# Eleven of sixteen states split, dt*x formed in state 9, and the first C rows of each pass spread into the convolution's banks

## The chip, the cores and the metric

One Trainium2 chip, all eight of its cores. Every core runs the same program on its own data (a batch of the input and one half of the queries), without talking to the others. The metric is the device time of the slowest core, in microseconds. The engines of a core are named as in the profile: PE is TensorE, DVE VectorE, ACT ScalarE, POOL GpSimd, SP the engine that issues the DMAs.

## The reference

Two passes of a selective-scan block (the first over all four batches, the second over the core's own), then an attention and a mixture of experts. The change touches only the two passes:

```
xn = leaky_relu(batchnorm(x));  u = xn as tokens;  un = layernorm(u)          # C = 128 channels
xm, z = split(un @ W_in)                                                      # E = 256 each
xm = silu(causal_conv(xm, 4 taps) + conv_b)
dbl = xm @ W_xp                                                               # R = 8, N = 16
dt = softplus(dbl[:R] @ W_dt + b_dt);  B = dbl[R:R+N];  C = dbl[R+N:]
h[n] = exp(dt * A[n]) * h[n] + dt * B[n] * xm        # for each of N = 16 states, along the tokens
y = sum over n of C[n] * h[n] + Dp * xm
out = u + (y * silu(z)) @ W_out
```

## The kernel before

The tokens are cut into tiles of 512 (CH). The first pass (stage 0) has 32 tiles, the second (stage 1) has 8. The 256 channels lie as two halves of 128 partitions. Within a tile the work runs over the 16 states n, and each engine has its own hand-written loop over t and n (the function `ssm` in each engine's block). Engines meet only through semaphores. What else a tile needs stands at fixed states of that loop, by the tables `PE_AT`, `ACT_AT`, `DVE_AT`, `POOL_AT` (lines 31 to 35).

For one state of one tile:

- ACT forms the decays exp(dt*A[n]) ahead of time, three states early (`LEAD`), into the ring `work` (line 603).
- DVE multiplies dt*x by the row of B (`inputs`), then scans both halves (`scans`, line 730), writing into `work`.
- POOL multiplies the two scanned halves by the row of C (`read_out`, line 828) into the ring `hc` of three slots.
- PE adds `hc` into `psum_y` by an identity matrix (`gather`, line 436), two states late (`LATE`).

A state in the table `SPLIT` is done otherwise. Its input for the second half is formed by POOL, two states early (`split_input`, line 818, into `up`). DVE forms only the first half (line 707, 512 columns in place of the 1024 of line 711). ACT puts the second half's decay into the bank `psum_u[1]`, which the missing input left free (`decay_in_bank`, line 609). That exp waits until every scan of the state before is done, and DVE's second scan (line 726) waits for it. `SPLIT` had ten states, 0, 2, 5, 7, 10 and 13 were whole.

Also in the loop: POOL forms dt*x of the next tile in state 10 (`step_x`, line 226) and the normalised rows of the tile after it in state 11 (`scale_rows`, line 216). ACT's `normed` (line 536) waits for `scale_rows` and stands in state 12, behind `decay_in_bank` of state 12. PE's convolution of that tile (line 380) waits for `normed`; it stands in four parts ahead of `gather` 11, 12, 13 and 14, in the places for states 13, 14, 15 and 0 of the next tile. `gather` 15 follows. DVE's `gated` (line 747) stands behind state 1 of the next tile, and waits until all 16 gathers of the tile before are done; PE's `skip` of the next tile then waits for `gated`. DVE's `residual` stands behind state 9, `statistics` (first pass only) behind state 10.

At the start of a pass the rows of the first two states go a shorter way than over DRAM: PE spreads four rows over the partitions (`spread_row`, line 411), rows 0 and 1 into `psum_u`, rows 2 and 3 both into `psum_y[0]`, so that the fourth has to wait until DVE has copied the third (`take_rows`, line 740). ACT's order there is decays of state 0, `place_dtx`, decays of states 1 and 2, then `carry` and `normed` of the second tile, whose convolution waits for `normed`.

Of the kernel before, what the change touches and what calls it, by code (L numbers as in the profile page):

```python
# [21 lines left out]

BC_GROUP, BC_SLOTS, BC_COPIES = 2, 4, 16
LEAD = 3
SPLIT = (1, 3, 4, 6, 8, 9, 11, 12, 14, 15)
UP_SLOTS, UP_LEAD = 3, 2

OPEN = 1
# [3 lines left out]
PE_AT = dict(gate=(2, 2), skip=2, dbl=4, step=(5, 5), finish=8, centre=8, var=9, conv=((13, 14), (15, 16)))  # L32
ACT_AT = dict(silu=1, rows=4, softplus=6, centred=8, rstd=10, normed=12, affine=14, kept=3)
DVE_AT = dict(gated=1, residual=9, statistics=10)
POOL_AT = dict(scale_rows=11, step_x=10)
LATE = 2


# [2 lines left out]
def hybrid_kernel(nc, x, bn_gamma, bn_beta, ln_gamma, ln_beta, W_in, conv_w, conv_b, W_xp, W_dt, b_dt, A_log, Dp,  # L41
# [30 lines left out]
    with ExitStack() as ctx:  # L72
# [117 lines left out]
            return psum_u[h] if t in FIRST else prep[h]  # L190

        def spread_bank(r):
            return psum_u[r] if r < HALVES else psum_y[0]

        def bc_loaded(g):

# [69 lines left out]
        with nc.Block() as block:  # L266
# [78 lines left out]
            def _(pe):  # L345
# [24 lines left out]
                def conv(t, h, taps):  # L370

                    if 0 in taps:
                        pe.wait_ge(S["normed_ready"], OPEN + t + 1)
                        if t in SECOND:
                            pe.wait_ge(S[f"xm_ready{h}"], OPEN + t)
                        elif h:
                            pe.wait_ge(S["dt_ready1"], OPEN + t)
                            pe.wait_ge(S["resid_done"], OPEN + max(t - 2, 0))
                    for k in taps:
                        last = mm(prep[h][:, :], w_cv[:, k, h * P:(h + 1) * P], un[:, t % 2, k:k + CH],  # L380
                                  start=k == 0, stop=k == TAPS - 1)
                    if TAPS - 1 in taps:
                        last.then_inc(S[f"conv_ready{h}"], 1)
# [20 lines left out]
                def spread_row(t, r):  # L404

                    pe.wait_ge(S["rows_ready"], OPEN + t + 1)
                    if r < HALVES:
                        pe.wait_ge(S[f"zs_ready{r}"], OPEN + t + 1)
                    elif r > HALVES:
                        pe.wait_ge(S["bc_loaded0"], OPEN + 16 * (t * BC_GROUPS // BC_SLOTS) + 4 * r)  # L410
                    mm(spread_bank(r)[:, :], ident[0:ROWS, r:r + 1].to_broadcast([ROWS, P]), xp_rows[:, :],
                       start=True, stop=True).then_inc(S["row_spread"], 1)

# [83 lines left out]
            def _(act):  # L497
# [156 lines left out]
                for s in range(STAGES):  # L654
# [25 lines left out]
                    rstd(t0 + 1)  # L680
                    decays(t0, 0)
                    place_dtx(t0)
                    for n in range(1, LEAD):
                        decays(t0, n)
                    carry(t0 + 1, 1)
                    normed(t0 + 1)
                    for q in range(COUNT[s]):
                        ssm(s, q)
                    for g in range((N - AT["kept"] + GROUP - 1) // GROUP, N // GROUP):
# [764 lines left out]
```

## Time and profile before

| | us |
|---|---|
| two runs, median | 2794.02 (2784.51 and 2803.53) |
| the profiled execution | 2803.34 |
| its span on the slowest core (core 3) | 2801.5 |
| spans of the eight cores | 2758.1 to 2801.5 |
| busy on core 3: PE, DVE, POOL, ACT | 2522.5, 2467.1, 2128.2, 1640.0 |

The two passes fill the time from about 70 to about 2415 us of the span; what follows (attention and experts) is not touched. Within the passes DVE is the busiest engine in elements, but the eight cores, which run the same program, differ by 43 us, and they differ in the TensorE clock that was granted. So the profile is read tile by tile: the period from one `gated` to the next on DVE, and how much of it DVE sat idle.

### The profile page before, as it was taken

The page shows a single profiled execution, that of the slowest core. Times are in us where ns is not written, and L with a number is a line of the kernel's source. Part 1 is how long each engine was busy: PE and PEld are TensorE (multiplying, and loading weights), DVE is VectorE, ACT ScalarE, POOL GpSimd, SP SyncE. Part 2 cuts the span into 40 slices and gives each one's busy share as a digit, 9 for nine tenths or more (in the row PEclk, how much of TensorE's full clock was granted, in tenths as well). Part 3 has the DMA queues.
Part 4 walks back from the last instruction along what each step waited for, and adds up shares of the span by engine and source line. Part 5 has one row for each costly group of instructions (what it writes and reads, how often), then busy time and mean ns, then how long its engine had stood idle before and what let it go on. Part 6 is the DMA issues. An engine that isn't in the chain of part 4 may idle for free. (4 is left out here: it accounts for less than half of the span.)

```text
span 2801.5 us, 22085 instructions; the slowest of 8 cores (2758.1 to 2801.5 us)
## 1 busy us (share of the span) xinstructions
PE 2522.5 (90%) x5105; PEld 1004.8 (36%) x5105; DVE 2467.1 (88%) x2550; ACT 1640.0 (59%) x2699; POOL 2128.2 (76%) x1136
## 2 busy tenths in 40 slices
PE   3889988998899889998999899966889988899998
PEld 1333333333333333333333333322333333344432
DVE  3899999999999999999999999994999999657765
ACT  3666666666666656666666656644666664366651
POOL 0899998999989998999989998993899999600000
PEclk9997899779977997799779987997987897899999
DMA  5767777677767767677767777663777676100000
GB/s 154 175 160 169 167 165 165 155 175 166 165 157 168 171 165 166 152 181 163 165 152 177 167 162 166 158 160 67 194 169 172 154 177 162 29 1 0 0 1 15
DMA packets 83922, 391.19 MB, mean 140 GB/s; under 512 B 18488, under 2 KB 21200, under 8 KB 42448
## 3 DMA queue, kind: packets, MB, share of 16 engines
q1 hardware_dynamic: 83792, 389.79, 59.6%
q8 instruction: 41, 0.67, 0.1%
q14 instruction: 89, 0.73, 0.1%
HBM read 346.77 MB, written 42.99 MB: 139 GB/s over the span
## 5 line engine op out<-in xcount | busy, mean ns | idle before, releaser
L828 POOL TENSOR_TENSOR hc<-work,bc_ring 128x1024 f32<-128x1024 f32 x640 | 1504.1, 2356 | 185.3 <-DVE work L730 120.1
L436 PE MATMUL y_banks<-hc,ident 128*128 128x512 f32 x2560 | 1383.9, 682 | 163.9 <-POOL hc L828 163.6
L730 DVE TENSOR_TENSOR_SCAN work<-work,kept,u_banks 128x512 f32<-128x512 f32 x770 | 962.9, 1273 | 19.9
L436 PEld LDWEIGHTS y_banks<-hc,ident 128*128 128x128 f32 x2560 | 530.4, 214 | 964.5 <-issue 647.6
L609 ACT ACTIVATE u_banks<-dt_s,A_s 128x512 f32<-128x512 f32 x400 | 276.5, 691 | 690.7 <-DVE work L730 490.3
L603 ACT ACTIVATE work<-dt_s,A_s 128x512 f32<-128x512 f32 x880 | 601.7, 711 | 0.9
L818 POOL TENSOR_TENSOR up<-dtx,bc_ring 128x512 f32<-128x512 f32 x400 | 508.8, 1272 | 4.9 <-DVE bc_ring L740 4.9
L726 DVE TENSOR_TENSOR_SCAN work<-u_banks,kept,up 128x512 f32<-128x512 f32 x350 | 440.3, 1258 | 0.0
L380 PE MATMUL prep_banks<-un,w_cv 128*128 128x512 f32 x640 | 348.0, 675 | 12.7 <-ACT un L536 12.1
L711 DVE TENSOR_TENSOR u_banks<-dtx_banks,bc_ring 128x1024 f32<-128x1024 f32 x240 | 295.4, 1231 | 9.7
L707 DVE TENSOR_TENSOR u_banks<-dtx_banks,bc_ring 128x512 f32<-128x512 f32 x400 | 270.1, 675 | 0.0
L380 PEld LDWEIGHTS prep_banks<-un,w_cv 128*128 128x128 f32 x640 | 138.0, 219 | 209.9 <-issue 183.3
L1220 ACT ACTIVATE e<-t0s,nk 128x512 f32<-128x512 f32 x128 | 92.0, 722 | 94.6 <-DVE t0s L1280 93.5
L730 DVE TENSOR_TENSOR_SCAN work<-work,cols,u_banks 128x512 f32<-128x512 f32 x110 | 137.6, 1273 | 2.8
L216 POOL TENSOR_TENSOR ln<-ln 128x512 f32<-128x512 f32 x38 | 48.3, 1271 | 106.9 <-ACT ln L530 106.9
L747 DVE TENSOR_TENSOR yg<-zs,y_banks 128x512 f32<-128x512 f32 x80 | 51.2, 681 | 73.1 <-PE y_banks L436 73.1
L1153 PE MATMUL y_banks<-QTs,KTs 128*128 128x512 f32 x176 | 91.9, 608 | 10.1 <-DVE t0s L1280 9.2
L552 ACT ACTIVATE zs<-prep_banks 128x512 f32<-128x512 f32 x76 | 45.4, 598 | 84.2 <-PE prep_banks L367 84.2
L429 PE MATMUL y_banks<-xm,D_diag 128*128 128x512 f32 x160 | 86.8, 671 | 6.8 <-DVE yg L747 6.8
L1280 DVE TENSOR_TENSOR t0s<-y_banks,nq 128x512 f32<-128x512 f32 x88 | 60.3, 689 | 35.4 <-PE y_banks L1153 35.3
L367 PE MATMUL prep_banks<-un,w_z 128*128 128x512 f32 x152 | 81.2, 660 | 10.4 <-ACT xm L545 10.4
L226 POOL TENSOR_TENSOR dtx<-dt_s,xm 128x1024 f32<-128x1024 f32 x38 | 89.4, 2353 | 0.0
(210 smaller groups left out, 2118.9 us busy)
## 6 DMA issues: line engine op xcount, KB each, us to landing
bc_ring<-bc_rows_dram SPq DMA_DIRECT2D x318, 1024.0 KB, 7.3
bc_rows_dram<-xp_rows SPq DMA_DIRECT2D x40, 1024.0 KB, 13.4
X<-in_x_dram SPq DMA_DIRECT2D x5, 2048.0 KB, 16.0
work<-in_L_conv_conv_w_dram SPq DMA_DIRECT2D x2, 512.0 KB
out_dram<-X SPq DMA_DIRECT2D x4, 256.0 KB, 2.5
ew<-in_L_ffn_expert_w_dram SPq DMA_DIRECT2D x1, 512.0 KB
work<-in_L_conv_W_in_dram SPq DMA_DIRECT2D x2, 128.0 KB
w_z<-in_L_conv_W_in_dram SPq DMA_DIRECT2D x2, 128.0 KB
```

Source lines behind the costliest of these rows:

```text
L380: last = mm(prep[h][:, :], w_cv[:, k, h * P:(h + 1) * P], un[:, t % 2, k:k + CH], start=k == 0, stop=k == TAPS - 1)
L436: last = mm(psum_y[h][:, :], ident[:, :], hc[:, (t * N + n) % HRING, h, :], start=False, stop=n == N - 1)
L603: go(work[:, g % WRING, h, :], dt_s[:, t % 2, h, :], ACT.Exp, scale=A_s[:, stage_of(t) * HALVES + h, n:n + 1]).then_inc(S["decay_ready"], 1)
L609: go(psum_u[1][:, :], dt_s[:, t % 2, 1, :], ACT.Exp, scale=A_s[:, stage_of(t) * HALVES + 1, n:n + 1]).then_inc(S["decay_banked"], 1)
L707: dve.tensor_tensor(psum_u[0][:, :], psum_dtx[0][:, :], bc_row(g, 0), ALU.mult).then_inc(S["inputs_done"], 1)
L711: dve.tensor_tensor(u_banks[:, :, :], dtx_banks[:, :, :], row, ALU.mult).then_inc(S["inputs_done"], 1)
L726: dve.tensor_tensor_scan(slot, psum_u[1][:, :], up[:, i % UP_SLOTS, :], first, ALU.mult, ALU.add).then_inc(S["scan_done"], 1)
L730: dve.tensor_tensor_scan(slot, slot, psum_u[h][:, :], first, ALU.mult, ALU.add).then_inc(S["scan_done"], 1)
L818: TT(up[:, i % UP_SLOTS, :], dtx[:, t % 2, 1, :], bc_row(g, 0), ALU.mult).then_inc(S["up_done"], 1)
L828: TT(hc[:, g % HRING, :, :], work[:, g % WRING, :, :], bc_row(g, 1).rearrange("p (o c) -> p o c", o=1).to_broadcast([P, HALVES, CH]), ALU. ...
L1153: mm(bank[k % 3][:, :], KTs[:, k * P:(k + 1) * P], part(QTs, c), start=True, stop=True).then_inc(S["scores_ready"], 1)
L1220: go(e1[:, k % 2, :], t0s[:, k % 2, :], ACT.Exp, bias=nk2[:, k:k + 1], scale=2.0).then_inc(S["inner_exp_done"], 1)
```

## The change

`SPLIT` gets eleven states: 5 and 13 come in, 11 goes out. Whole are now 0, 2, 7, 10 and 11. `step_x` moves from state 10 to state 9. At the start of a pass rows 2 and 3 are spread into the two banks of the convolution (`prep`), which are free there, so that no spread waits for a copy; in exchange the second tile's convolution waits until DVE has copied the rows. ACT does `carry` and `normed` of the second tile ahead of the decays of states 1 and 2.

```diff
-SPLIT = (1, 3, 4, 6, 8, 9, 11, 12, 14, 15)
+SPLIT = (1, 3, 4, 5, 6, 8, 9, 12, 13, 14, 15)
...
-POOL_AT = dict(scale_rows=11, step_x=10)
+POOL_AT = dict(scale_rows=11, step_x=9)
...
         def spread_bank(r):
-            return psum_u[r] if r < HALVES else psum_y[0]
+            return psum_u[r] if r < HALVES else prep[r - HALVES]
...
                         if t in SECOND:
-                            pe.wait_ge(S[f"xm_ready{h}"], OPEN + t)
+                            pe.wait_ge(*bc_loaded((t - 1) * BC_GROUPS))
...
                     pe.wait_ge(S["rows_ready"], OPEN + t + 1)
-                    if r < HALVES:
-                        pe.wait_ge(S[f"zs_ready{r}"], OPEN + t + 1)
-                    elif r > HALVES:
-                        pe.wait_ge(S["bc_loaded0"], OPEN + 16 * (t * BC_GROUPS // BC_SLOTS) + 4 * r)
+                    pe.wait_ge(S[f"zs_ready{r}" if r < HALVES else f"xm_ready{r - HALVES}"], OPEN + t + 1)
...
                     place_dtx(t0)
+                    carry(t0 + 1, 1)
+                    normed(t0 + 1)
                     for n in range(1, LEAD):
                         decays(t0, n)
-                    carry(t0 + 1, 1)
-                    normed(t0 + 1)
```

What this does to the order of instructions is shown at three places. The first is POOL in the middle of a tile. Names: `up` is a split state's input, `hc` a state's product with the C row, `dtx` is `step_x`, `ln` is `scale_rows`. Before, from `hc` of states 4 and 5 on:

```order
L828 TENSOR_TENSOR hc<-work,bc_ring 128x1024 x2
L818 TENSOR_TENSOR up<-dtx,bc_ring 128x512
L828 TENSOR_TENSOR hc<-work,bc_ring 128x1024
L818 TENSOR_TENSOR up<-dtx,bc_ring 128x512
L828 TENSOR_TENSOR hc<-work,bc_ring 128x1024 x2
L818 TENSOR_TENSOR up<-dtx,bc_ring 128x512
L828 TENSOR_TENSOR hc<-work,bc_ring 128x1024
L818 TENSOR_TENSOR up<-dtx,bc_ring 128x512
L226 TENSOR_TENSOR dtx<-dt_s,xm 128x1024
L828 TENSOR_TENSOR hc<-work,bc_ring 128x1024
L216 TENSOR_TENSOR ln<-ln 128x512
L828 TENSOR_TENSOR hc<-work,bc_ring 128x1024
```

And POOL of the changed kernel (its lines are three lower), from `up` of state 6 on, one row ahead of `hc` of states 4 and 5:

```order
L815 TENSOR_TENSOR up<-dtx,bc_ring 128x512
L825 TENSOR_TENSOR hc<-work,bc_ring 128x1024 x2
L815 TENSOR_TENSOR up<-dtx,bc_ring 128x512
L825 TENSOR_TENSOR hc<-work,bc_ring 128x1024
L815 TENSOR_TENSOR up<-dtx,bc_ring 128x512
L825 TENSOR_TENSOR hc<-work,bc_ring 128x1024 x2
L226 TENSOR_TENSOR dtx<-dt_s,xm 128x1024
L825 TENSOR_TENSOR hc<-work,bc_ring 128x1024
L815 TENSOR_TENSOR up<-dtx,bc_ring 128x512
L825 TENSOR_TENSOR hc<-work,bc_ring 128x1024
L216 TENSOR_TENSOR ln<-ln 128x512
L815 TENSOR_TENSOR up<-dtx,bc_ring 128x512
```

Between `hc` 8 and `hc` 10 there stood two `up` and the `dtx`, with the `dtx` and an `up` right ahead of `hc` 10; now the `dtx` stands ahead of `hc` 9 and one `up` ahead of `hc` 10. The `up` of state 11 is gone, that of state 5 stands earlier (ahead of `hc` 3, above this piece), and that of state 13 stands new behind `ln`.

The second place is ACT at the start of a pass, from the decays of state 0. Before:

```order
L603 ACTIVATE work<-dt_s,A_s 128x512 x2
L583 COPY dtx_banks<-dtx 128x1024
L603 ACTIVATE work<-dt_s,A_s 128x512 x3
L511 COPY un<-un 128x3
L536 ACTIVATE un<-ln,vec 128x512
L603 ACTIVATE work<-dt_s,A_s 128x512
```

ACT of the changed kernel at the same place:

```order
L600 ACTIVATE work<-dt_s,A_s 128x512 x2
L580 COPY dtx_banks<-dtx 128x1024
L508 COPY un<-un 128x3
L533 ACTIVATE un<-ln,vec 128x512
L600 ACTIVATE work<-dt_s,A_s 128x512 x4
```

`carry` and `normed` (the two rows that write `un`) moved ahead of three decays.

The third place is PE at the start of a pass, the four spreads and the first matmul of the second tile's convolution, with what they wait for. Before:

```order
L411 MATMUL u_banks<-xp_rows,ident 128x512 [waits zs_ready0,rows_ready]
L411 MATMUL u_banks<-xp_rows,ident 128x512 [waits zs_ready1,rows_ready]
L411 MATMUL y_banks<-xp_rows,ident 128x512 [waits rows_ready]
L411 MATMUL y_banks<-xp_rows,ident 128x512 [waits bc_loaded0,rows_ready]
L380 MATMUL prep_banks<-un,w_cv 128x512 [waits xm_ready0,normed_ready]
```

PE of the changed kernel at the same place:

```order
L408 MATMUL u_banks<-xp_rows,ident 128x512 [waits zs_ready0,rows_ready]
L408 MATMUL u_banks<-xp_rows,ident 128x512 [waits zs_ready1,rows_ready]
L408 MATMUL prep_banks<-xp_rows,ident 128x512 [waits xm_ready0,rows_ready]
L408 MATMUL prep_banks<-xp_rows,ident 128x512 [waits xm_ready1,rows_ready]
L380 MATMUL prep_banks<-un,w_cv 128x512 [waits bc_loaded0,normed_ready]
```

The wait for the copied rows moved from the fourth spread to the convolution.

## Rows read from the trace of the kernel before

**Rows 1.** Spans and mean granted TensorE clock, of two of the eight cores.

```profile
core 0: 2766.3 us, clock 0.951
core 3: 2801.5 us, clock 0.879
```

**Rows 2.** Both passes on core 3: busy us (x instructions), granted clock, DMA.

```profile
75.00:2380.00 2305.00, 2105.64 (x4083) 829.19 (x4082) 2163.81 (x2057) 1405.20 (x2311) 2081.11 (x1100) 0.87 0.70 163
```

**Rows 3.** Idle time of DVE ahead of line 747 on core 3: us, times.

```profile
  PE y_banks L436: 73.1, 31
```

**Rows 4.** The same on core 0.

```profile
  PE y_banks L436: 37.6, 24
```

**Rows 5.** Timeline of DVE, core 3: start, duration, operation, xcount, [idle before].

```profile
1060.27 0.67 DVE L707 TENSOR_TENSOR u_banks<-dtx_banks,bc_ring 128x512 f32<-128x512 f32 x1
...
1063.35 0.67 DVE L707 TENSOR_TENSOR u_banks<-dtx_banks,bc_ring 128x512 f32<-128x512 f32 x1
...
1066.55 1.23 DVE L711 TENSOR_TENSOR u_banks<-dtx_banks,bc_ring 128x1024 f32<-128x1024 f32 x1
...
1070.18 0.67 DVE L707 TENSOR_TENSOR u_banks<-dtx_banks,bc_ring 128x512 f32<-128x512 f32 x1
...
1113.48 1.28 DVE L747 TENSOR_TENSOR yg<-zs,y_banks 128x512 f32<-128x512 f32 x2 [2.41 <-PE y_banks L436]
```

**Rows 6.** Timeline of DVE, core 3, the gated product of an earlier tile.

```profile
997.61 1.28 DVE L747 TENSOR_TENSOR yg<-zs,y_banks 128x512 f32<-128x512 f32 x2 [1.57 <-PE y_banks L436]
```

**Rows 7.** Timeline of POOL, core 3, the tile of rows 5.

```profile
1060.52 2.36 POOL L828 TENSOR_TENSOR hc<-work,bc_ring 128x1024 f32<-128x1024 f32 x1 [2.72 <-DVE work L730]
...
1086.22 1.26 POOL L818 TENSOR_TENSOR up<-dtx,bc_ring 128x512 f32<-128x512 f32 x1
1087.45 2.35 POOL L226 TENSOR_TENSOR dtx<-dt_s,xm 128x1024 f32<-128x1024 f32 x1
1089.76 2.34 POOL L828 TENSOR_TENSOR hc<-work,bc_ring 128x1024 f32<-128x1024 f32 x1
1092.07 1.26 POOL L216 TENSOR_TENSOR ln<-ln 128x512 f32<-128x512 f32 x1
```

**Rows 8.** Timeline of ACT, core 3, the same tile, state 12.

```profile
1091.18 0.69 ACT L609 ACTIVATE u_banks<-dt_s,A_s 128x512 f32<-128x512 f32 x1 [2.25 <-DVE work L726]
...
1093.36 0.82 ACT L536 ACTIVATE un<-ln,vec 128x512 f32<-128x512 f32 x1 [0.76 <-POOL ln L216]
```

**Rows 9.** Timeline of PE, core 3, the same tile (a matmul is two records).

```profile
1092.15 2.39 PE L436 MATMUL y_banks<-hc,ident 128*128 128x512 f32 x4 [1.06 <-POOL hc L828]
1094.37 2.27 PE L380 MATMUL prep_banks<-un,w_cv 128*128 128x512 f32 x4
```

**Rows 10.** Stretch of PE on core 3: busy, granted clock.

```profile
1092.00:1113.00 21.00, 20.84 (x40) 0.81 0.65 151
```

**Rows 11.** Timeline of PE on core 0, gather 10 of a tile.

```profile
1074.96 3.78 PE L436 MATMUL y_banks<-hc,ident 128*128 128x512 f32 x4 [3.85 <-POOL hc L828]
```

**Rows 12.** Stretches of PE on core 0, from rows 11 on: busy, granted clock.

```profile
1074.50:1080.00 5.50, 5.04 (x6) 0.50 0.19 33
1080.00:1095.00 15.00, 15.00 (x36) 0.98 0.81 188
```

**Rows 13.** Timeline of PE in the attention, core 3, behind an idle gap.

```profile
2538.04 1.12 PE L1153 MATMUL y_banks<-QTs,KTs 128*128 128x512 f32 x2 [2.92 <-DVE t0s L1280]
```

**Rows 14.** The same on core 0.

```profile
2500.78 2.08 PE L1153 MATMUL y_banks<-QTs,KTs 128*128 128x512 f32 x2 [2.92 <-DVE t0s L1280]
```

**Rows 15.** Timeline of ACT, core 3, the next tile, state 9.

```profile
1138.79 0.68 ACT L609 ACTIVATE u_banks<-dt_s,A_s 128x512 f32<-128x512 f32 x1
```

**Rows 16.** Timeline of all engines, core 3, start of the first pass.

```profile
69.62 1.94 ACT L603 ACTIVATE work<-dt_s,A_s 128x512 f32<-128x512 f32 x3
...
72.61 10.16 PE L380 MATMUL prep_banks<-un,w_cv 128*128 128x512 f32 x16 [2.14 <-ACT un L536]
...
88.56 1.28 DVE L726 TENSOR_TENSOR_SCAN work<-u_banks,cols,up 128x512 f32<-128x512 f32 x1 [4.73 <-ACT u_banks L609]
```

## The prediction

> **What bounds the kernel now.** I read first the spans and clocks of the cores. Core 0 and core 3 do the same work, yet core 3, with a mean granted clock of 0.879 against 0.951, takes 35 us longer [rows 1]. So TensorE has a part in the time, although DVE is the busiest of the elementwise engines: 2163.8 us of 2305 in the two passes [rows 2].
>
> The idle time of DVE ahead of its gated product (line 747) tells where. On core 3 DVE waits there for PE's last gather 31 times, 73.1 us in all [rows 3], on core 0 24 times, 37.6 us [rows 4]. The 36 us between them are the difference of the spans. Where there is no such wait, DVE runs without a gap, so each tile has two competing lengths: DVE's own work, and a path that ends in PE's tail.
>
> DVE's own work, from the timeline [rows 5]: from state 3 to state 4 it is 3.08 us (a split state behind which a split state comes), from 4 to 5 3.20 us (split, then whole: 0.12 more, since the whole state's product waits for both scans), from 5 to 6 3.63 us (whole). The gated product at 1113.48 is 58.04 behind the one before it, with 2.41 waited: 55.63 us without the wait.
>
> The path by PE: `normed` starts at 1093.36, held up by POOL's `scale_rows`, which started at 1092.07 [rows 7, 8]; the convolution starts at 1094.37 [rows 9], and from there nine blocks of four records run back to back (four of the convolution, gathers 11 to 15). At the granted clock of 0.81 forty records fill 20.84 us, so a block is 2.1 us [rows 10], and nine are 18.9: 1094.37 + 18.9 = 1113.3, where DVE goes on. On core 0 there is no stretch at 0.81 in this tile, but one at 0.50, the lower level of 1.2 GHz: gather 10 found PE idle for 3.85 us, and the 5.5 us from it on ran at 0.50, the 15 us behind them at 0.98, where 36 records take 15.00 us, 1.67 a block [rows 11, 12].
>
> I sorted the rows of line 747 on core 3 by their wait. Of 36 boundaries between tiles that both have a full tail, 22 wait 2.1 to 3.0 us, 5 wait 1.5 to 1.6 us (one of them [rows 6]) and 9 do not wait. The 22 have their tail at 0.81, 6 of them only its second part, behind a stretch at 0.50. The 5 have only the stretch at 0.50.
>
> **The change, part by part.**
>
> *DVE.* State 5 becomes split (3.63 to 3.08), state 13 too, state 11 becomes whole: one whole state less, 0.55 us. Of the pairs "split, then whole" without another instruction between, there were four (0, 5, 7, 13), and two stay (0 and 7; 10 has the residual and 2 the gated product between, 11 the statistics): 2 x 0.12 = 0.24. Together 0.79 us a tile: 54.85 without a wait. For 40 tiles **-31.6 us**.
>
> *POOL.* Pitches in the timeline: an `up` 1.23 us, `dtx` and `hc` 2.31 [rows 7]; `ln` is of an `up`'s size. A tile costs 16 x 2.31 + 10 x 1.23 + 2.31 + 1.23 = 52.8 us, and with an eleventh `up` 54.0. That is under 54.85, so what decides is the order. I follow it from `hc` 2, which DVE releases at 1060.52. Behind it come `up` 5, `hc` 3, `up` 6, `hc` 4, `hc` 5, `up` 8, `hc` 6, `up` 9, `hc` 7: 6 x 2.31 + 4 x 1.23 = 18.8, to 1079.3. DVE ends state 8 at 1060.27 + 4 x 3.08 + 0.12 + 3.63 + 3.08 = 1079.42, and `hc` 8 follows 0.25 later. Then `dtx`, `hc` 9, `up` 12, `hc` 10 end at 1079.67 + 4 x 2.31 + 1.23 = 1090.1, where they ended at 1092.07. The `up` that came in stands where POOL waited anyway. That is 1.9 us earlier for gather 10 and for `scale_rows`, now done at 1091.4. POOL then waits 0.37 us a tile in all, 54.4 against DVE's 54.85 in the first pass. In the second, without statistics, DVE would need 54.3, and POOL sets about 0.15 more: 6 boundaries, **+0.9 us**.
>
> *ACT.* `normed` is not 1.9 us earlier, as it stands behind the bank exp of state 12, which waits for DVE's state 11 (1091.18, [rows 8]). DVE ends that one about where it did: 0.67 saved by state 5, 0.55 given back by state 11. So the exp starts at 1091.04, the decay behind it ends at 92.3, `normed` runs 92.6 to 93.4, and the convolution starts at 1093.6 in place of 1094.37: 0.76 us earlier. At 0.81 this is all that PE's tail gains. One thing takes from it. In the following tile the bank exp of state 9 starts 25.31 us behind the gated product [rows 5, 15], behind a copy that waits for PE; in the frame of rows 5 that is 1080.75 to 81.4. DVE will want it at 1079.42 + 1.91 = 1081.33. It wanted it 0.68 later before, so the cover is gone and some 0.15 us are lost. I take 0.6 us of gain for a tile at 0.81, against 0.79 on DVE: the wait grows by 0.2 in 16 of the 22 tiles, **+3.2 us**.
>
> *PE's clock.* The long idle stretch ahead of gather 10 came of two `up` and the `dtx` between `hc` 8 and `hc` 10. Now `hc` 8, 9 and 10 end at 1082.0, 86.6 and 90.1. With 1.7 us a gather PE is idle for 2.9, 1.8 and then 1.6 us until the convolution. The trace has idle gaps of 2.92 us in the attention. Behind one of them two records took 1.12 us [rows 13], behind another 2.08 us [rows 14]; of twelve such gaps on cores 0, 3, 4 and 6 eleven are of the first kind. So I take it that the clock stays up. If it does fall, it falls 5 us earlier and is up again sooner in the tail. The five waits of 1.57 then vanish, as a tail of 9 x 1.67 = 15.0 us from 1093.6 ends before DVE is ready at 55.44 + 54.85 = 1110.3: **-7.9 us**. Of the six waits with both stretches, between nothing and 1.8 us goes; I take 0.9 each, **-5.4 us**.
>
> *The start of a pass.* Three exps (1.85 us) no longer stand ahead of `normed`, and so of the convolution at 72.61 [rows 16]. The convolution's new wait, for the copied rows, costs nothing: without the round trip over the copy they are in place at about 70.0, and it would start at 70.8. The chain convolution, x, z, table, decays, bank exp of state 3 ends in DVE's wait of 4.73 us before 88.56 [rows 16]. It moves by 1.85, and one exp less stands in it (state 5 is now split), 0.62: 2.47 us, twice: **-4.9 us**.
>
> **The sum**: -31.6 + 0.9 + 3.2 - 7.9 - 5.4 - 4.9 = -45.7 us. Against the profiled execution, 2803.3 (span 2801.5), that is 2757.6. The median of the runs is 2794.0, 9.3 below that execution, and less 45.7 it is 2748.3. I predict **2748 us**, 1.6% less.
>
> **The rivals.**
>
> *The clock still falls ahead of gather 10.* For it: the one gap of twelve [rows 14], and that work is thin around it. Then the 13.3 us of the clock's part stay: 2762 us. Chance 0.17.
>
> *Denser work brings more of 0.81.* PE would do the same records in less time, and only some cores have stretches at 0.81 now. If all 36 boundaries of the slowest core were such ones, each would wait 54.85 + 2.6. Waits were 73.1 [rows 3], and would be 36 x 2.6 and some 12 at the ends of the passes: +32; with -31.6 of DVE and -4.9 at the starts this is -4, or 2790 us. The Trainium skill, "TensorE: Matmul & The Clock Gate", Part 1, says that a peak-current limit takes a whole die to 13/16 of the clock once a third core of it runs dense matmuls. Its level agrees with the 0.81 here, but its reach does not: core 0 has hardly any of it, while core 3 of the same die has much [rows 1]. Chance 0.12.
>
> *Less of 0.81 on the slowest core.* A core like core 0 has 37.6 us of waits [rows 4], and 26 of them would vanish with the 0.50 stretches: -31.6 - 26 - 4.9 + 0.9 = -62 from its own time. If the slowest core lies between both kinds, 2730 to 2738. Chance 0.20.
>
> *POOL becomes the pace, and it is slower.* POOL's slack falls to 0.45 us a tile. If its products ran longer beside more scans, every 0.03 us on an `hc` above 2.356 would come through to the tile. All the gain is eaten when a tile takes 1.2 us more (`hc` 0.10 longer), and by 2% slower it is 2.6 us, `hc` at 2.52: 2850 us. Against it: `hc` takes 2.33 to 2.39 in the timelines, beside whole and split states alike. Chance 0.04. That the change does nothing is no case: the whole state is gone from DVE in any event.
>
> **How the numbers follow.** My forecast has 0.47, spread over about 2738 to 2760. A measurement of this kernel tells 2% from no change, that is 55.9 us, a time below 2738. That takes the third rival's 0.20 for the most part and the lower edge of my own: 0.27 faster. Slower by 2% is the last rival, 0.04. The rest, 0.69, is within 2%. The range from 2726 to 2786 leaves out the last rival, the far end of the second, and a little below.
>
> **What would show it.** In the profile of the changed kernel: periods near 54.85 us wherever line 744 (the old 747) has no wait; `hc` 10 followed by `ln` and not preceded by a PE gap over 3 us, and no stretch at 0.50 ahead of the convolution on core 0; waits of 2.4 to 2.6 left only at 0.81; at the start of a pass the first convolution about 1.8 us and DVE's first late scan about 2.5 us earlier. A POOL without idle time before `hc` 8, DVE waiting for `up` or for a bank exp in each tile, or a mean clock below 0.87 on the slowest core would each make it wrong.

## The result, and the profile after

The changed kernel is faster. All times are device microseconds of the slowest core. In some executions of either kernel the cores of a die run at a lower clock and take some per cent longer, and the rest of the table and the times and ratios of the experiments leave those out.

| | before | changed |
|---|---|---|
| median of all runs | 2804.6 (10 runs) | 2720.4 (11 runs) |
| ratio, 95% interval | 1 | 0.9685 (0.9639 to 0.9731) |
| slowest core's span, mean over the executions of this study, on several chips | 2789.7 (30) | 2711.7 (10) |
| shortest span of any core in them | 2758.3 | 2688.4 |

That is 3.2% less, some 85 us where I had forecast 46. The last two rows are the ones to keep in mind. The best core went from 2758 to 2688 (-70 us), the slowest from 2790 to 2712 (-78 us). Execution by execution, the slowest core is 26 us behind the best before and 16 us behind it now, so most of the 78 us came to every core.

In the profiled execution of the changed kernel (2767.3 us), cores 2 and 3 ran the attention, where the change does nothing, at a clock of 0.79 to 0.80; the other six had 0.96 there. So whole spans are taken from a second execution (2713.3 us, called e11 below), and the passes from core 3 of the first. Spans and clocks of that second execution:

```profile
core 0: 2711.4 us, clock 0.947
core 4: 2707.0 us, clock 0.946
```

The cores differ by 4 us here, where they differed by 43 in the profile before; in the ten executions of the changed kernel it is 4 to 27.

Two views of the changed kernel's core 3 in the passes: the window from 75 to 2300 us (busy us of PE, PEld, DVE, ACT and POOL, then PE's granted clock), and DVE's idle time ahead of its gated product, now line 744.

```profile
75.00:2300.00 2225.00, 1929.67 (x4109) 748.42 (x4109) 2152.74 (x2076) 1410.32 (x2324) 2146.19 (x1151) 0.96 0.73 170
```

```profile
  PE y_banks L433: 9.9, 4
```

They answer to [rows 2, 3]: a clock of 0.96 in place of 0.87, and 9.9 us of waits in place of 73.1. Of the 9.9, 9.5 are the two waits at the ends of the passes. But core 3, one of the two with the longest waits before, is now one of the two with the shortest: in the same execution cores 0 and 1 wait 31 us and cores 4 to 7 20 to 21. On the slowest core of the second execution, and of a third one (e18), the same view shows 20.7 and 27.2 us:

```profile
  PE y_banks L433: 20.7, 8
```

```profile
  PE y_banks L433: 27.2, 11
```

Timeline of DVE, core 3 of the changed kernel, two gated products in succession:

```profile
1063.34 1.26 DVE L744 TENSOR_TENSOR yg<-zs,y_banks 128x512 f32<-128x512 f32 x2
...
1118.06 1.26 DVE L744 TENSOR_TENSOR yg<-zs,y_banks 128x512 f32<-128x512 f32 x2
```

The period is 54.72 us with no wait, against 55.63 [rows 5]. POOL in the same tile, from `hc` 8 on:

```profile
1087.56 2.36 POOL L825 TENSOR_TENSOR hc<-work,bc_ring 128x1024 f32<-128x1024 f32 x1 [0.31 <-DVE work L723]
1089.88 2.36 POOL L226 TENSOR_TENSOR dtx<-dt_s,xm 128x1024 f32<-128x1024 f32 x1
1092.20 2.34 POOL L825 TENSOR_TENSOR hc<-work,bc_ring 128x1024 f32<-128x1024 f32 x1
1094.50 1.27 POOL L815 TENSOR_TENSOR up<-dtx,bc_ring 128x512 f32<-128x512 f32 x1
1095.72 2.35 POOL L825 TENSOR_TENSOR hc<-work,bc_ring 128x1024 f32<-128x1024 f32 x1
1098.02 1.27 POOL L216 TENSOR_TENSOR ln<-ln 128x512 f32<-128x512 f32 x1
```

Its queue runs nearly as worked out: it is idle for 0.31 us ahead of `hc` 8 and for 0.26 ahead of `hc` 2, and no product is longer than before. PE behind it, gathers 9 and 10 and the convolution:

```profile
1094.59 1.98 PE L433 MATMUL y_banks<-hc,ident 128*128 128x512 f32 x4 [2.55 <-POOL hc L825]
1098.12 1.98 PE L433 MATMUL y_banks<-hc,ident 128*128 128x512 f32 x4 [1.54 <-POOL hc L825]
1101.30 1.98 PE L380 MATMUL prep_banks<-un,w_cv 128*128 128x512 f32 x4 [1.20 <-ACT un L533]
```

The gap of 3.85 us [rows 11] has become three of 2.55, 1.54 and 1.20. Gather 9 takes 1.98 us where gather 10 took 3.78, so the clock did not fall in this tile. The stretch, to be held against [rows 10, 12]:

```profile
1092.00:1113.00 21.00, 15.70 (x36) 6.43 (x36) 20.62 (x21) 9.92 (x17) 21.00 (x13) 1.00 0.62 138
```

This tile does not stand for all. Gather 9 finds the same gap of about 2.56 us in each of the 30 tiles from 165 to 1751 us on this core. In 14 of them, neighbours from 766 to 1478 us, it takes 1.98 us; in the 16 others the clock falls. Seven tiles earlier gathers 9 and 10 take 5.51 us in one stretch, where in the tile above they take 1.98 us each:

```profile
711.56 5.51 PE L433 MATMUL y_banks<-hc,ident 128*128 128x512 f32 x8 [2.56 <-POOL hc L825]
718.27 1.99 PE L380 MATMUL prep_banks<-un,w_cv 128*128 128x512 f32 x4 [1.20 <-ACT un L533]
```

The clock is up again when the convolution starts, and the gated product at 735.03 does not wait. So the waits behind the falls vanished in these tiles because the fall comes earlier, not because there is none. In the kernel before, core 0 has a fall behind its gap of 3.85 us in every tile up to 1751 us.

What is left of the 0.81 on the slower cores looks like this (core 4, DVE, an episode of three tiles):

```profile
790.80 1.28 DVE L744 TENSOR_TENSOR yg<-zs,y_banks 128x512 f32<-128x512 f32 x2 [0.93 <-PE y_banks L433]
848.20 1.28 DVE L744 TENSOR_TENSOR yg<-zs,y_banks 128x512 f32<-128x512 f32 x2 [2.39 <-PE y_banks L433]
905.60 1.28 DVE L744 TENSOR_TENSOR yg<-zs,y_banks 128x512 f32<-128x512 f32 x2 [2.39 <-PE y_banks L433]
```

A tile at 0.81 takes 57.40 us (848.20 to 905.60). Core 4 has two such episodes in the first pass, core 3 none. In the kernel before, core 3 had 18 waits of 2 us or more in the 32 tiles. The second episode of core 4 begins at about 1443 us, after eight tiles in which the clock never fell:

```profile
1000.00:1440.00 440.00, 378.19 (x839) 148.60 (x839) 434.13 (x419) 287.79 (x476) 435.40 (x234) 1.00 0.77 172
1446.00:1456.00 10.00, 10.00 (x20) 4.19 (x19) 9.11 (x9) 5.28 (x9) 10.00 (x6) 0.81 0.90 208
```

So a stretch at 0.81 does not need a fall to 0.50 just ahead of it.

One measure serves for all that follows: the first pass from 140 to 1900 us cut into windows of 5 us, and the share of them with a granted clock of 0.79 to 0.82 ("at 0.81"), and with one under 0.75 ("low": the clock was at 0.50 for a part). Before: 46 and 47% at 0.81 on cores 2 and 3, 20 and 21% on cores 4 and 5, 1 to 2% on the other four; low 9 to 11% on all. Changed, in its second execution: 6 to 7% at 0.81 on all eight, low 6 to 8%. In its first: 13 to 17% on cores 4 to 7, 25% on cores 0 and 1, 1% on cores 2 and 3, low 5 to 10%. Each share is of one execution, and between two of one kernel it differs as much as this, so small differences in it mean nothing.

### The profile page after: what moved, and what is told of

Read it like the earlier page. It is cut to its first block and busy times, and to the rows that moved or that the text cites. A ratio compares the mean times of both kernels' runs of the same rounds, so it can differ in the third digit from the quotient of the medians.

```text
span 2765.5 us, 22172 instructions; the slowest of 8 cores (2705.4 to 2765.5 us)
## 1 busy us (share of the span) xinstructions
PE 2404.7 (87%) x5105; PEld 943.1 (34%) x5105; DVE 2436.2 (88%) x2550; ACT 1639.9 (59%) x2699; POOL 2174.2 (79%) x1176
## 5 line engine op out<-in xcount | busy, mean ns | idle before, releaser
L433 PE MATMUL y_banks<-hc,ident 128*128 128x512 f32 x2560 | 1256.5, 626 | 165.7 <-POOL hc L825 165.3
L727 DVE TENSOR_TENSOR_SCAN work<-work,kept,u_banks 128x512 f32<-128x512 f32 x735 | 921.8, 1274 | 19.8
L433 PEld LDWEIGHTS y_banks<-hc,ident 128*128 128x128 f32 x2560 | 476.5, 195 | 897.7 <-issue 496.9
L606 ACT ACTIVATE u_banks<-dt_s,A_s 128x512 f32<-128x512 f32 x440 | 304.6, 692 | 734.1 <-DVE work L727 452.2
L815 POOL TENSOR_TENSOR up<-dtx,bc_ring 128x512 f32<-128x512 f32 x440 | 562.3, 1278 | 1.9 <-DVE bc_ring L737 1.3
L723 DVE TENSOR_TENSOR_SCAN work<-u_banks,kept,up 128x512 f32<-128x512 f32 x385 | 484.3, 1258 | 0.0
L380 PE MATMUL prep_banks<-un,w_cv 128*128 128x512 f32 x640 | 316.9, 621 | 42.8 <-ACT un L533 42.8
L708 DVE TENSOR_TENSOR u_banks<-dtx_banks,bc_ring 128x1024 f32<-128x1024 f32 x200 | 245.6, 1228 | 7.8 <-ACT dtx_banks L580 0.6
L1288 DVE TENSOR_TENSOR acc<-acc,probs 128x512 f32<-128x512 f32 x120 | 81.5, 682 | 2.2 <-ACT probs L1225 2.1
L1157 PE MATMUL dtx_banks<-probs,Vs 128*128 128x512 f32 x128 | 79.7, 716 | 0.6 <-ACT probs L1225 0.6
```

Of the source, the lines that this page charges most:

```text
L433: last = mm(psum_y[h][:, :], ident[:, :], hc[:, (t * N + n) % HRING, h, :], start=False, stop=n == N - 1)
L606: go(psum_u[1][:, :], dt_s[:, t % 2, 1, :], ACT.Exp, scale=A_s[:, stage_of(t) * HALVES + 1, n:n + 1]).then_inc(S["decay_banked"], 1)
L708: dve.tensor_tensor(u_banks[:, :, :], dtx_banks[:, :, :], row, ALU.mult).then_inc(S["inputs_done"], 1)
L723: dve.tensor_tensor_scan(slot, psum_u[1][:, :], up[:, i % UP_SLOTS, :], first, ALU.mult, ALU.add).then_inc(S["scan_done"], 1)
L727: dve.tensor_tensor_scan(slot, slot, psum_u[h][:, :], first, ALU.mult, ALU.add).then_inc(S["scan_done"], 1)
L815: TT(up[:, i % UP_SLOTS, :], dtx[:, t % 2, 1, :], bc_row(g, 0), ALU.mult).then_inc(S["up_done"], 1)
```

## The experiments

The question was why the slowest core gained 78 us, not 46. Theory A: the long gap in TensorE's work ahead of gather 10 brings both the falls to 0.50 and the stretches at 0.81, and the change cut it. Rivals: how much of 0.81 a core gets is a matter of the run and the chip, not of the gap (B in the expectations); it went with the whole state less on DVE; or denser work brings 0.81, so that it should rise (C). The ratio of each run is to the kernel before on the same chip.

**e1, one edit undone: dt\*x back in state 10.**

```diff
-POOL_AT = dict(scale_rows=11, step_x=9)
+POOL_AT = dict(scale_rows=11, step_x=10)
```

> The changed kernel with one thing put back: dt*x is formed in state 10 again, so that POOL has an up and the dt*x between hc 9 and hc 10. DVE's work is that of the changed kernel (54.72 us a tile without a wait). PE should again be idle for about 4 us ahead of gather 10, and fall to a granted clock of 0.50 there. Theory A (the stretches at 0.81 follow from the stretches at 0.50 and the catching up behind them): the 0.50 comes back and with it the 0.81 on some core, mean clock of the slowest core 0.88 to 0.92, 2745 to 2765 us. Theory B (how much of 0.81 a core gets has to do with the run and the chip, not with the gap): only the waits behind the 0.50 come back, at most 1.2 us in every second tile, 2715 to 2735 us, clocks near those of the changed kernel less 0.015.

Measured 2761.5 to 2763.6 us, ratio 0.9839 (0.9808 to 0.987). The gap is back, and with it waits at the gated product of 45.9 us on core 0:

```profile
1119.32 3.08 PE L433 MATMUL y_banks<-hc,ident 128*128 128x512 f32 x4 [3.84 <-POOL hc L825]
```

```profile
  PE y_banks L433: 45.9, 20
```

At 0.81 are 30 to 40% of the first pass, on all eight cores. DVE's saving is in this kernel, so it is not what took the 0.81 away. One number in `POOL_AT` is worth some 50 us (2762.9 in the mean, beside 2712.3 for the changed kernel with the old start, e4, on this chip), and the rest of the change the other 45 (2807.8 for the kernel before on this chip).

**e9, as e1, with the gap filled: two matmuls a tile ahead of gather 10**, into a bank that is dead there.

```diff
+                        if norm and k in {12: 2}:
+                            pe.wait_ge(S["var_ln"], OPEN + t + 3)
+                            for i in range({12: 2}[k]):
+                                mm(bank_a[:, :], ident[:, :], xm[:, t % 2, i % 2, :], start=True, stop=True)
```

> The changed kernel with dt*x back in state 10 (2761 to 2764 us, granted clock 0.900 on its slowest core) and the two matmuls of real data ahead of gather 10, as in the filler experiment on the kernel before. POOL, DVE and ACT are those of the first experiment, only PE's idle gap is filled. If PE's gap is all that state 10 costs: back to 2706 to 2725 us, clocks of 0.94 and more. If something else of state 10 costs (the later release of gather 10 and of the normalised rows): a third or more of the 45 us stays, 2735 us or more.

Measured 2720.1, 2720.4 and 2733.5 us, ratio 0.9754 (0.9687 to 0.982), at 0.81 1 to 14%. Core 0, which has 1%, has no wait but the two at the passes' ends; the slowest two cores still wait 30 us:

```profile
  PE y_banks L433: 9.1, 2
```

State 10 costs little once the gap is filled, although POOL's queue is as late as in e1: 2724.7 us in the mean, 11 more than the one run of the changed kernel beside it (e11, 2713.3), where e1 costs 50. The gap's effect on PE's clock is most of the price, not POOL's order.

**e2, the kernel before with the same filler.**

> The kernel before with two matmuls of real data (identity times xm, into a bank that is dead at that point) ahead of gather 10 in each tile with a layer norm to prepare; they change no result. The idle gap of 3.85 us becomes about 2.1, PE does 1.7 us more a tile. DVE, POOL and ACT stay as they are (55.64 us a tile without a wait). Theory A: no 0.50 ahead of gather 10, and the 0.81 goes with it although PE is denser; waits of DVE for the last gather fall from 37 to 73 us to about 12, 2735 to 2755 us. Theory B: 0.50 gone but 0.81 as before, 2775 to 2790 us. Theory C (0.81 follows PE's density): more of 0.81 than before, 2800 us or more.

Measured 2754.2 and 2755.1 us, ratio 0.9811 (0.9781 to 0.984); at 0.81 1 to 7%, low 4 to 5%. More than half of the gain, from two useless matmuls, with DVE's and POOL's order untouched. The slowest core's mean clock is 0.951 in both runs, where it is 0.868 to 0.878 in the four of the kernel before beside them. So B falls here: the chip is the same, and only the gap is another.

**e10, e2 with a weight of zeros**, so that the filler's operands don't matter.

```diff
-                                mm(bank_a[:, :], ident[:, :], xm[:, t % 2, i % 2, :], start=True, stop=True)
+                                mm(bank_a[:, :], zero_c.to_broadcast([P, P]), xm[:, t % 2, i % 2, :], start=True, stop=True)
```

> The filler experiment on the kernel before (2754 to 2755 us) with weights of zero in place of the identity, so that PE is as busy but multiplies by zero. If it is enough that PE isn't idle: the same, 2750 to 2760 us. If the 0.81 follows from a jump in the arithmetic that is really done, the 0.50 vanishes but the 0.81 stays: 2775 to 2800 us.

Measured 2745.6 to 2753.6 us (four runs), ratio 0.9842 (0.9789 to 0.9895), at 0.81 1% on every core. What counts is that PE is busy, not what it multiplies. The interval overlaps that of e2.

```profile
1119.55 2.61 PE L436 MATMUL y_banks<-hc,ident 128*128 128x512 f32 x4 [2.13 <-POOL hc L832]
1121.95 3.00 PE L380 MATMUL prep_banks<-un,w_cv 128*128 128x512 f32 x4
```

```profile
  PE y_banks L436: 14.1, 21
```

The gap is only cut to 2.13 us, and in two tiles of three the clock still falls behind it (3.00 us for a block of 1.88). It falls for less, and the waits go from 37.6 us [rows 4] to 14.1 on core 0, and from 34 to 73 us to 14 to 24 over all cores.

**e15 and e16, the control: the same two matmuls where PE is busy anyway**, in state 7, adding zero to `psum_y`. The gap stays (3.85 us in the traces; the two expectations give it as 2.92).

```diff
+                        if norm and k == 7:
+                            for i in range(2):
+                                mm(psum_y[i][:, :], zero_c.to_broadcast([P, P]), xm[:, t % 2, i, :], start=False, stop=False)
```

> The kernel before with the same two zero-weight matmuls a tile, put where TensorE is already busy (state 7) instead of ahead of gather 10. The gap of 2.92 us ahead of gather 10 stays. Theory (the gap matters): nothing changes, 2780-2810 us, stretches at 0.81 on some cores at 20-47% of the first pass. Rival (two more matmuls a tile help wherever they stand, since TensorE is then idle for less of the tile): 2745-2765 us like the kernel with them in the gap, 0.81 at 1-7%.

> The kernel of e15 once more (the kernel before, two zero-weight matmuls a tile where TensorE is already busy, the gap of 2.92 us ahead of gather 10 left), since the chip of e15 had hardly any stretches at 0.81 in the kernel before either (2765 to 2779 us), so that it could not tell the theories apart. Beside a kernel before that shows them (2780 to 2810 us): if the gap matters, this one stays there too, with 20% or more of the first pass at 0.81 on some cores; if the amount of work matters, it comes to 2758-2770 us with under 10% at 0.81. Its best core should again be near 2758 us in both, since the fall to 0.50 ahead of gather 10 stays.

e15: one run, 2767.8 us, on a chip where the kernel before took only 2765.5 to 2779.1. On 0.81 it tells nothing, as there is hardly any (1 to 2% on every core, with the old gap in place). On the falls it does: low stays at 9 to 10%, and the cores take 2758 to 2766 us, where those of e10 took 2734 to 2747. e16, on another chip: 2782.3 to 2812.5 us (five runs) beside 2779.5 to 2814.8 (four), ratio 0.999 (0.9897 to 1.0084); at 0.81 2 to 18%, low 8 to 10%. Its PE has the old gap, and its spans spread as those of the kernel before:

```profile
1074.20 3.56 PE L436 MATMUL y_banks<-hc,ident 128*128 128x512 f32 x4 [3.85 <-POOL hc L831]
```

```profile
core 0: 2758.6 us, clock 0.952
...
core 5: 2785.2 us, clock 0.924
```

The same work in another place gives nothing that shows: the place, the gap, is what matters for the time, although this interval and that of e10 (0.9789 to 0.9895) only just part. Whether it lowers the share at 0.81 a little can't be told from one profile. Its 2 to 18% lies under e16's own expectation of 20% and more.

**e5, dt\*x in state 9 in the kernel before, and e6, that with state 5 split in place of 11 (ten splits).** e5 is the change of e1 the other way round; e6 is

```diff
-SPLIT = (1, 3, 4, 6, 8, 9, 11, 12, 14, 15)
+SPLIT = (1, 3, 4, 5, 6, 8, 9, 12, 14, 15)
...
-POOL_AT = dict(scale_rows=11, step_x=10)
+POOL_AT = dict(scale_rows=11, step_x=9)
```

> The kernel before with dt*x in state 9, and nothing else. The long idle gap of PE (about 4 us) should move from ahead of gather 10 to ahead of gather 9. DVE stays at 55.64 us a tile without a wait. The fall to 0.50 stays, but now it lies one gather earlier, and TensorE is at its full clock again when the convolution starts, so the tail is not late. Theory A1 (the fall itself, or the jump from 0.50, brings the 0.81): 0.81 stays, clocks of the slowest core 0.88 to 0.92, 2780 to 2805 us. Theory A2 (the 0.81 is brought by PE running late and without a gap over the end of the tile into the next): almost no 0.81, waits for the last gather as few as in the filler experiment, 2740 to 2760 us.

> The kernel before with dt*x in state 9 and state 5 split in place of state 11: ten split states as before, so DVE saves only one pair 'split, then whole' (0.12 us a tile, 55.5 us), but hc 8, 9 and 10 are spaced as in the changed kernel, with gaps of PE under 3 us. Theories A1 and A2 both: no 0.50, almost no 0.81, about 2735 to 2750 us. If the gain of the changed kernel came from the eleventh state beyond DVE's 0.79 us a tile, it would be 2780 us or more.

e5: 2763.5 to 2777.5 us, ratio 0.9933 (0.99 to 0.9967). e6: 2749.8, 2757.2 and 2760.0, ratio 0.9871 (0.982 to 0.9922). In e5 the gap has moved but not shrunk, and gathers 9 and 10 run slow behind it:

```profile
1012.28 5.52 PE L436 MATMUL y_banks<-hc,ident 128*128 128x512 f32 x8 [3.86 <-POOL hc L828]
```

It is 5 us earlier, so the tail recovers: waits of 30.6 us on core 0, 13 to 24% at 0.81. Moving dt\*x alone is worth 0.7%. The `up` of state 11 has to go from there as well: e6, with DVE's tile only 0.2 us shorter, is worth 1.3%. e6's tile takes 55.39 us, so the 11th split is 0.67 us of the tile.

But e6 missed its expectation (almost no 0.81, 2735 to 2750 us). Its gap is that of the changed kernel, and 6 to 10% are at 0.81 on six cores, but 30% on cores 6 and 7. The first stretch of core 6 behind those of the pass's start begins at about 906 us, behind a gather that had run at the full clock:

```profile
893.24 1.98 PE L436 MATMUL y_banks<-hc,ident 128*128 128x512 f32 x4 [2.57 <-POOL hc L828]
```

```profile
910.00:970.00 60.00, 59.05 (x110) 23.15 (x109) 58.71 (x56) 36.92 (x61) 56.54 (x30) 0.81 0.79 174
```

So cutting the gap to 2.56 us is not enough to keep every core from 0.81, and theory A stands on firmer ground for the time than for the 0.81.

**e3, the changed kernel with three such matmuls** (two ahead of gather 9, one ahead of gather 10), **and e7, with four real ones in the tail.** Both ask whether denser work brings 0.81. The diff is e7's.

```diff
+                        if norm and k in (13, 14):
+                            pe.wait_ge(S["resid_done"], OPEN + t)
+                            for i in range(2):
+                                mm(bank_b[:, :], ident[:, :], xm[:, t % 2, 1, :], start=True, stop=True)
```

> The changed kernel with three more matmuls of real data a tile (two ahead of gather 9, one ahead of gather 10), in gaps of 2.56 and 1.54 us; no result changes. PE is busy some 47 of 54.7 us at the full clock in place of 44.4, more than in the kernel before (44.4 of 55.6 to 56.9), and nothing falls to 0.50. Theory A: as the changed kernel, 2706 to 2722 us. Theory C (density): 0.81 comes on as in the kernel before or worse, 2750 us or more.

> The changed kernel with four more matmuls of real data a tile (3.4 us), two behind each half of the first convolution's matmuls, in the tail (states 13 and 14), where PE runs without a gap anyway; they go to a bank that is dead and change no result. Nothing falls to 0.50, but PE is now late and runs over the end of the tile. At the full clock a tile gets a wait of about 2.3 us: 57.1 us, 2790 us in all. Theory A1: clocks stay at 0.96 and above, 2785 to 2805 us. Theory A2: 0.81 comes for much of the time on most cores, the tail is 6 to 7 us late then, 2850 us or more, clocks of 0.83 to 0.90.

e3: 2722.8 to 2723.4 us, ratio 0.9698 (0.9676 to 0.972), at 0.81 1 to 6%, low 2 to 3%. Denser, and no more of 0.81 than in the changed kernel: C falls. It is not faster either (e4 took 2708.6 to 2718.7 on that chip): its waits, other than at the passes' ends, are in the first three tiles of a pass. e7: 2825.9 to 2834.0, ratio 1.0144 (1.0079 to 1.0209). It lengthens the tail, so nearly each tile waits:

```profile
  PE y_banks L433: 126.4, 38
```

```profile
1100.00:1110.00 10.00, 8.92 (x15) 3.63 (x15) 9.86 (x11) 5.48 (x10) 10.00 (x6) 0.68 0.68 151
```

Its gap of 2.56 us is that of the changed kernel, yet the clock falls behind it in 24 of 27 tiles of core 0, in place of 16 of 30. The expectation had no fall, and its time came out between its two forecasts. But only 5 to 7% are at 0.81. So a fall to 0.50 does not by itself bring 0.81, and neither does work that runs late over the end of the tile (its theory A2).

**The start of a pass: e8, the kernel before with the new start alone; e4 and e12, the changed kernel with the old one.** The diff is the last four pieces of the change, put in or taken out.

> The kernel before with only the new start of the passes. DVE's first late scan comes 1.85 us earlier (the decay of state 5 is still one of two ahead of it), so 3.7 us for both starts. In the tiles nothing changes, 0.81 as before: 2780 to 2803 us. A rival: some of it is hidden in the first tiles' waits for the last gather, 0 to 2 us.

> The changed kernel with the start of both passes as before (the third and fourth row through one bank, normed behind the decays). By the prediction each start costs 2.5 us less 0 to 1.2: 3 to 5 us more than the changed kernel, tiles unchanged at 54.72 us. A rival: the start is hidden, and there is no difference.

> The changed kernel with the old start of the passes once more, beside the changed kernel on the same chip. If a new start is worth 2.5 us each, 5 us more than its neighbour; if it is hidden in the first tiles' wait for PE, no difference.

e8: 2784.4 to 2804.1 us, ratio 1.0005 (0.9976 to 1.0034). e4: 2708.6, 2709.8, 2718.7; e12: 2707.9 to 2709.9, ratio 0.9696 (0.9617 to 0.9776), beside the changed kernel run once more (e11), which took 2713.3. The 4.9 us show in none of them. They are there in the timeline (core 3 of the changed kernel; the `dtx` product, the convolution, the first late scan):

```profile
65.42 1.23 DVE L226 TENSOR_TENSOR dtx<-dt_s,xm 128x1024 f32<-128x1024 f32 x1 [19.97 <-ACT dt_s L564]
...
71.11 9.67 PE L380 MATMUL prep_banks<-un,w_cv 128*128 128x512 f32 x16 [2.16 <-ACT un L533]
...
85.97 1.28 DVE L723 TENSOR_TENSOR_SCAN work<-u_banks,cols,up 128x512 f32<-128x512 f32 x1 [3.32 <-ACT u_banks L606]
```

The scan starts 20.55 us behind the `dtx` product; in e12 on core 0 22.90. But in e11 all is given back by the first gated product:

```profile
138.11 1.29 DVE L744 TENSOR_TENSOR yg<-zs,y_banks 128x512 f32<-128x512 f32 x2 [2.76 <-PE y_banks L433]
195.32 1.29 DVE L744 TENSOR_TENSOR yg<-zs,y_banks 128x512 f32<-128x512 f32 x2 [2.39 <-PE y_banks L433]
```

```profile
131.00:138.00 7.00, 7.00 (x15) 2.99 (x14) 4.31 (x5) 3.97 (x6) 7.00 (x5) 0.81 0.96 219
```

The first two tiles ran at 0.81, and the product starts at 138.1 where core 3 above had it at 133.2.

**e13, e14 and e17: can the rest be had?** The changed kernel with two zero-weight matmuls ahead of gather 9 (e13, e17), and that with the old start (e14).

> The changed kernel with two matmuls by a weight of zeros ahead of gather 9 in every tile, so that TensorE's idle gap there (2.56 us of a tile of 54.7) shrinks to under 1 us. Theory (the gap that TensorE spends waiting for the dt*x rows is what brings the stretches at 0.50 and 0.81, and those cost the slowest core some 15 to 29 us over the best one): stretches below 0.75 fall to 2-4% of the first pass, those at 0.81 to 1-3% on every core, the slowest core comes near 2695-2710 us. Rival (the stretches at 0.81 come with the amount of TensorE's work): more of them, 2715-2740. Rival (what is left is not the gap): 2710-2720, no change.

> As the run before it, with the pass start of the kernel before (C rows of the first group gathered by the old matmul and bank). With the stretches at 0.81 out of the way at the pass starts, the two starts can be compared. If the new start is worth its 2.4 us a pass, this is some 5 us slower than the kernel with the new start; if the first tiles' wait takes the gain back, both are equal within 3 us.

> The kernel of e13 once more (changed kernel, two zero-weight matmuls ahead of gather 9), beside the changed kernel on the same chip (next run). Theory (the changed kernel's excess over its best core is stretches at 0.81 and 0.50 that its gap of 2.56 us brings): 2693-2700 us, 10 to 20 us below the changed kernel, all cores within 6 us of each other. Rival (on a chip with more stretches at 0.81 the two matmuls don't remove them): 2705-2725, no difference.

> The changed kernel beside the two runs above: 2705-2720 us, its best core near 2690 us, its slowest core 15 to 25 us above it with 5% or more of the first pass at 0.81. Rival (the chip decides, and here hardly any stretch is at 0.81): 2693-2700 us.

e13: 2696.1, 2696.1 and 2696.6 us, ratio 0.9727 (0.9691 to 0.9764), at most two of the 352 windows at 0.81, low 2 to 3%, all cores between 2690 and 2695. The gap is 0.85 us:

```profile
1095.49 1.98 PE L433 MATMUL y_banks<-hc,ident 128*128 128x512 f32 x4 [0.85 <-POOL hc L829]
```

That was the chip with hardly any stretches at 0.81 (e15's), and the changed kernel did not run on it. On the chip of e16, e17 took 2716.2, 2728.2 and 2750.6, and the changed kernel beside it (e18) 2719.0 and 2723.7. The rival of e17's expectation held, though two of its three times lie above the 2725 us it gave: the filler halves the low windows (2 to 3% against 5 to 8%), but 1 to 13% stay at 0.81 against 7 to 15%, and no gain shows. So no version is shown to beat the changed kernel. e14 took 2716.5 us (one run), with the first tiles of cores 0 and 1 at 0.81 and a lower clock on cores 2 and 3 behind the passes (0.93). Its cores 4 to 7, which had none, took 2694.9 to 2696.8 us, those of e13 2689.8 to 2693.4: the new start gives 4 to 5 us to a core at full clock, in one profile of each.

## Why the prediction was wrong

**The step that failed** is "the wait grows by 0.2 in 16 of the 22 tiles, +3.2 us", with the six mixed waits beside it. It held the number of tiles at 0.81 fixed and priced only what a tile gains. By it, 73.1 + 3.2 - 7.9 - 5.4 = 63 us of waits would have stayed on the slowest core. 20.7 and 27.2 were measured, 36 to 42 us fewer, and the forecast of 2748.3 was 28 us above the median of all runs, 35 above the mean of the ten in the table (2713.5). The price was right: a tile at 0.81 takes 57.40 us, 54.85 + 2.6 = 57.45 expected. It even rose. Before, it cost a core 2.4 us of wait in place of the 0.6 that a core like core 0 had on the average; now it is 2.4 in place of none. The number fell, from 22 tiles of 36 to four or so, with part of another two to four. The runs e1, e9, e2 and e10 trace the lost time to the gap ahead of gather 10, and e16 to the gap and not the amount of work. e6 shows that the short gap alone does not always keep the number low. I had counted the gap only for the waits of 1.57 and 1.8 us behind it.

**The rival that held** is "less of 0.81 on the slowest core", to which I gave 0.20. Its arithmetic for a core without 0.81 was -62. Core 7 of the kernel before against core 3 of the changed one, by their gated products:

| | before | changed | |
|---|---|---|---|
| first product starts | 137.1 | 133.2 | -4.0 |
| to the 32nd, 31 periods | 1741.2 | 1693.9 | -47.3 |
| to the first of the second pass | 108.8 | 105.0 | -3.8 |
| to the last, 7 periods | 388.4 | 378.8 | -9.6 |

Together -64.7. Of it 22 us are waits that vanished in the periods (26 forecast for such a core), 35 the tile's own work in 38 periods (0.79 forecast a tile, 0.92 measured; -31.6 + 0.9), and 7.8 the two starts (-4.9). Even so my 2730 to 2738 for this case was 20 us too high, because it placed the slowest core half way between both kinds.

**The rest, point by point.** DVE: a tile without a wait is 54.72 us (54.85 forecast). POOL as the pace: it did not come; `hc` takes 2.36 us, and POOL is idle for 0.57 us in the tile shown (0.37 forecast). In the second pass tiles take 54.3 to 54.6 us, so its small term stands. PE's gap ahead of gather 9: 2.55 us, 2.9 forecast, the next two 1.54 and 1.20 (1.8 and 1.6). "So I take it that the clock stays up" was wrong: it fell in 16 of 30 tiles of core 3, 5 to 10% of the windows are low, and on core 0 too there are falls ahead of the convolution, which the prediction named as a sign against it. The gaps of 2.92 us in the attention were no guide. It cost nothing, because the prediction's other sentence held: a fall there is over sooner. So the first rival, *the clock still falls*, came true in half the tiles, without its price of 13.3 us. The convolution starts relative to the `dtx` product 5.69 us behind, 7.53 before, so 1.84 earlier (about 1.8 forecast). The first late scan comes 2.4 to 2.9 us earlier than with the old start, as forecast, but the median does not show it. *More of 0.81 by denser work*, the rival at 0.12, went the wrong way, and e3 refutes it. The Trainium skill, "TensorE: Matmul & The Clock Gate", Part 1, has the peak-current limit take the whole die to 13/16 of the clock once a third core runs dense matmuls. In the kernel before, cores 2 and 3 had 46 and 47% of their windows at 0.81 and cores 0 and 1 of the same die 2%, and it was the less dense kernel that had more of it; here the measurement decides.

**What stays open.** What brings the stretches at 0.81. The fillers and e1 show that a long gap in PE's work goes with more of them, not why. A fall to 0.50 doesn't suffice (e7; core 0 before has one in every tile and 2% at 0.81) and isn't needed just ahead (core 4 at 1443 us, e6), more work elsewhere doesn't cure it (e16), and the chip has a part in it (the kernel before took 2765 to 2779 us on one, 2776 to 2810 on another). That a die's cores restart PE from the gap together would fit, but was not tested.

## What to carry to other kernels

When cores that run one program differ, take the best and the slowest apart: forecast the best core from the engines' work, and ask of the slowest what brings on its slow stretches and whether the change touches that cause. Don't carry their number over. Look at the longest idle gap that TensorE has in each tile; the position of one operation on another engine can decide it, and a throwaway matmul in the gap is a cheap test of what it costs. Compare only on one chip.

## What the hardware showed that I had not expected

Two matmuls by zeros a tile, in a gap of 3.85 us, took 1.6% off the whole kernel (e10), and the same two placed elsewhere nothing (e16, 0.999). The length of a gap does not decide alone whether the clock falls: behind the same 2.56 us it stayed at 1.00 in 14 tiles of one core of the changed kernel and fell in 16, in runs of neighbouring tiles; in e7 it fell in 24 of 27, and behind 2.13 us in two of three tiles of e10. Behind 3.85 us, on core 0 of the kernel before, it fell in every tile. And stretches at 0.81 come to neighbouring pairs of cores (2 and 3, 4 and 5 in the profile before), at shares of 46 and 21%, while the other two of the die have 2%.
